# The start-up of a two-block style-modulated convolution and feed-forward kernel: composing steps in 32-row tiles, work moved between engines, and one shorter feed-forward piece

### What is the reference?

```python
def cond(x, style, weights, biases, mod_w, mod_b):      # x: 128 x 32 x 512, 4 layers
    out = x
    for i, typ in enumerate(('same', 'upsample', 'same', 'downsample')):
        s = style @ mod_w[i].T + mod_b[i]               # 128 x 32
        weight = SCALE * weights[i] * s[:, None, :, None]          # K = 3
        demod = rsqrt(sum(weight * weight, axis=(2, 3)) + EPS)
        weight = weight * demod[:, :, None, None]
        out = conv(out, weight, typ) + biases[i]        # up/down layers also blur with [1,3,3,1]
    return out

def ffn0(x, w_gate_up, w_down):                         # 512 -> 2 x 1376 -> 512
    gate_up = x @ w_gate_up.T
    return (silu(gate_up[..., :1376]) * gate_up[..., 1376:]) @ w_down.T

def ffn1(x, up, down, perm):                            # 16 heads of 32 channels
    t = gelu(heads(x[:, perm]) @ up) @ down
    return t[:, argsort(perm)]

x = x + ffn0(cond(x, cond_512, *L0), ...)
x = x + ffn1(cond(x, cond_512, *L1), ...)
```

### Which lines change?

It makes these changes. (1) The second-layer lifts are computed by TensorE: GpSimd spreads the coefficients over an identity (`spread_tables`), TensorE multiplies by the weights (`second_lifts`, `last_second_lifts`), ScalarE copies the results (`keep_lifts`). (2) The Newton step of the demodulation and the layer factors go from VectorE to GpSimd, the squaring of the weights from VectorE to ScalarE and GpSimd; the sums of layer 2 of block 0 have their own small operand; the square root reads PSUM directly. (3) In the steps, parts whose contraction has only 32 useful rows are issued as 32-row products, next to each other in different rows and banks, in place of 128-row ones padded with zeros: stage 0 has 4 products of two halves as before, but 2 of them with 32 rows; stage 1 has 2 products of 128 rows and 2 of 32 rows in place of 4 of 128; stage 2 has 2 of 128 and 2 of 32 in place of 4 of 128. VectorE writes one more copy (`h1c`) in stage 0. (4) The idle products before the steps are 6, 3, 1, 1 in place of 6, 3, 5. (5) The short piece is number 6 instead of the last; its 64 remaining second units hold their high and low weights side by side, so that it takes 12 + 8 = 20 gate and up products in place of 24, and VectorE adds the two halves. (6) Initial loads are merged and reordered. Below, lines are cut to the core.

```diff
 FF = 1376
-FCH = [(c, min(P, FF - c)) for c in range(0, FF, P)]
-NF = len(FCH)
+NF = math.ceil(FF / P)
+SHORT, SHORT_ROWS = 6, FF % P
+REST = P // 2
+FCH = [(P * c, P) for c in range(SHORT)] + [(P * SHORT, SHORT_ROWS)]
+FCH += [(P * c + SHORT_ROWS, P) for c in range(SHORT, NF - 1)]
...
+        lift_products = bank[3][:, 0:N_REACH * BLOCKS * CH].rearrange("p (a l o) -> p a l o", a=N_REACH, l=BLOCKS)
+        last_products = bank[7][:, 0:N_LAST * BLOCKS * CH].rearrange("p (a l o) -> p a l o", a=N_LAST, l=BLOCKS)
...
+        def second_lifts(pe, part):
+            pe.wait_ge(first_in, 16)
+            pe.wait_ge(spread_ready, part + 1)
+            for a in (range(AHEAD), range(AHEAD, N_REACH))[part]:
+                last = MM(lift_products[:, a].rearrange("p l o -> p (l o)"),
+                          spread[own_rows, a].rearrange("p q o -> p (q o)"), w2, start=True, stop=True)
+            if part == 1:
+                last.then_inc(products_ready, 1)
+        def last_second_lifts(pe):
+            pe.wait_ge(spread_ready, 3)
+            for a in range(N_LAST):
+                last = MM(last_products[KT * CH:P, a].rearrange("p l o -> p (l o)"), last_spread[own_rows, a], w2,
+                          start=True, stop=True)
+            last.then_inc(products_ready, 1)
+        def keep_lifts(act, L, which):
+            act.wait_ge(products_ready, which + 1)
+            act.wait_ge(lift2_padded, 2 * (L + 1))
+            if which == 0:
+                pairs = [(lift2a[L][:, slice(*REACH), :], lift_products[:, :, L, :])]
+            else:
+                by_last = last_products[KT * CH:P, :, L, :]
+                pairs = [(lift2b[L][:, slice(*LAST_REACH), :], by_last), (lift2c[L][:], by_last[:, KT - LAST_REACH[0]:])]
+            for dst, src in pairs:
+                nc.scalar.activation(dst, src, ACT.Copy).then_inc(sems[L].lift2, 1)
+        N_LIFT2 = 3
...
+        def square_weights(act):
+            act.wait_ge(style_in, 16)
+            own = slice(2 * CH, 3 * CH)
+            nc.scalar.activation(first_squares[own], wio[own, 0], ACT.Square).then_inc(weights_squared, 1)
+            act.wait_ge(weights_squared, 1)
+            nc.scalar.activation(wio, wio, ACT.Square).then_inc(weights_squared, 1)
...
+        def add_squares(pool):
+            pool.wait_ge(weights_squared, 2)
+            G.tensor_tensor(wide_sum[:], wio[:, :, 0, :], wio[:, :, 1, :], ALU.add).then_inc(squares_added, 1)
+            pool.wait_ge(squares_added, 1)
+            some, rest = (x.unsqueeze(2).to_broadcast([P, BLOCKS, J, CH]) for x in (wide_sum[:], wio[:, :, 2, :]))
+            G.tensor_tensor(wsq[:], some, rest, ALU.add).then_inc(squares_added, 1)
+        def style_root(act, b, first):
+            act.wait_ge(eps_ready, 1)
+            act.wait_ge(prods, 2 if first else 3)
+            src, dst = (b[:, 0:TB], first_dj[:]) if first else (by_layer(b), dj[:])
+            nc.scalar.activation(dst, src, ACT.Sqrt, bias=eps[:, 0:1]).then_inc(roots, 1)
+            to = first_va[:] if first else va[:]
+            nc.scalar.activation(to, src, ACT.Copy, bias=EPS).then_inc(summed, 1)
...
+        def demodulation(pool, block):
+            pool.wait_ge(inverse, block + 1)
+            pool.wait_ge(summed, 2)
+            v, y, t = (x[:, layers_of(block), :] for x in (va, dj, newton))
+            done = 3 * block
+            G.tensor_tensor(t, y, y, ALU.mult).then_inc(refined, 1)
+            pool.wait_ge(refined, done + 1)
+            G.tensor_tensor(t, t, v, ALU.mult).then_inc(refined, 1)
+            pool.wait_ge(refined, done + 2)
+            G.tensor_scalar(t, t, -0.5, 1.5, ALU.mult, ALU.add).then_inc(refined, 1)
+            pool.wait_ge(refined, done + 3)
+            G.tensor_tensor(y, y, t, ALU.mult).then_inc(demodulated, 1)
         def diagonal(pool, L):
-            pool.wait_ge(const_in, 16)
+            pool.wait_ge(first_in, 16)
...
-                reached = slice(0, TL - 1) if which == 0 else slice(2, TL)
-                n = reached.stop - reached.start
-                missing = lift[:, TL - 1:TL, :] if which == 0 else lift[:, 0:2, :]
-                link(G.memset(missing, 0.0), wait=False)
-                lift, part = lift[:, reached, :], lift2_part[p0:p0 + m, reached, :]
-                for k in range(KT):
-                    w = w2r[L][p0:p0 + m, k, :].unsqueeze(1).to_broadcast([m, n, CH])
-                    f = coef[p0:p0 + m, which, k, reached].unsqueeze(2).to_broadcast([m, n, CH])
-                    if k == 0:
-                        link(G.tensor_tensor(lift, w, f, ALU.mult))
-                    else:
-                        link(G.tensor_tensor(part, w, f, ALU.mult))
-                        link(G.tensor_tensor(lift, lift, part, ALU.add))
-        N_LIFT2 = 2 * 2 * KT
         def factor(L, f, r, hh=None):
...
                 pe.wait_ge(X.seed, hh + 1)
-                rows_in = FIRST_ROWS[L]
-                MM(a[:, 0:HN], lift1[L][rows_in, 0:P], seeds[L][rows_in, half], start=True, stop=True)
+                last = MM(a[:, 0:HN], lift1[L][0:KT * CH, 0:P], seeds[L][0:KT * CH, half], start=True, stop=True)
+                if L == 0:
+                    last.then_inc(first_made, 1)
             if st == 1:
                 pe.wait_ge(X.lift2, N_LIFT2)
-                pe.wait_ge(lift2_padded, L + 1)
-                la, lb = (x.rearrange("p a b -> p (a b)") for x in (lift2a[L][:], lift2w[L][:]))
-                for c0, at in ((0, 0), (3 * CH, HN)):
-                    MM(a[:, at:at + HN], la[:, c0:c0 + P], h1a[:, half], start=True, stop=False)
-                    last = MM(a[:, at:at + HN], lb[:, c0:c0 + P], seeds[L][:, half], start=False, stop=True)
+                la, lb, lc = (x.rearrange("p a b -> p (a b)") for x in (lift2a[L][:], lift2b[L], lift2c[L][:]))
+                if L == 1:
+                    pe.wait_ge(S.kept, len(STEPS) - 1 + hh)
+                elif hh == 1:
+                    pe.wait_ge(N.lift2, N_LIFT2)
+                b = second_bank(L, hh)
+                MM(a[:, 0:HN], la[:, 0:P], h1a[:, half], start=True, stop=False)
+                MM(b[:, 0:HN], la[:, KT * CH:KT * CH + P], h1a[:, half], start=True, stop=False)
+                MM(a[:, 0:HN], lb[:, 0:P], h1b[L][:, half], start=False, stop=True)
+                last = MM(b[:, 0:HN], lc, h1c[:, half], start=False, stop=True)
                 last.then_inc(X.lifted, 1)
             if st == 2:
...
-                MM(a[:, HN:2 * HN], lift3b[L][:, P:2 * P], h2b[:, half], start=False, stop=True)
-        SIDE_BY_SIDE = ((0, 2), (1, 0))
-        FIRST_ROWS = (slice(0, P), slice(0, KT * CH))
+                k = slice(CH, 2 * CH)
+                MM(a[0:CH, HN:2 * HN], lift3b[L][k, P:P + CH], h2b[k, half], start=False, stop=False)
+                k = slice(0, CH)
+                MM(b[last_rows(L, n), 0:HN], lift3a[L][k, P:P + CH], h2a[k, half], start=True, stop=True)
+                MM(a[:, 0:HN], lift3b[L][:, 0:P], h2b[:, half], start=False, stop=True).then_inc(X.lifted, 1)
...
-            half, own = slice(hh * HN, (hh + 1) * HN), last_rows(L, n)
-            if st == 0:
-                rows_in, whole = FIRST_ROWS[L], own.start == P - CH
-                last = MM(a[:, HN:2 * HN] if whole else a[own, HN:2 * HN],
-                          lift1[L][rows_in, CH if whole else P:P + CH], seeds[L][rows_in, half], start=True, stop=True)
-            else:
-                last = MM(b[own, 0:HN], lift3a[L][:, P:P + CH], h2a[:, half], start=True, stop=True)
-            last.then_inc(sems[L].lifted, 1)
+            hh, k = n, slice((KT - 1) * CH, KT * CH)
+            half = slice(hh * HN, (hh + 1) * HN)
+            MM(first_end(L, hh), lift1[L][k, P:P + CH], seeds[L][k, half], start=True, stop=True).then_inc(sems[L].lifted, 1)
...
+            if st == 0:
+                dve.wait_ge(second_factors, 1)
+            if st == 1:
+                dve.wait_ge(layer_factors, L + 1)
+            if st == 2:
+                dve.wait_ge(taps_cleared, 1)
             full, own = slice(0, P), last_rows(L, n)
-            tiles = {0: ((h1a, a, 0, full), (h1b[L], a, HN, own)), 1: ((h2a, a, 0, full), (h2b, a, HN, full)),
+            from_end = (bank[4], 0) if L == 0 else (a, HN)
+            tiles = {0: ((h1a, a, 0, full), (h1b[L], *from_end, own), (h1c, *from_end, own)), 1: ((h2a, a, 0, full), (h2b, second_bank(L, hh), 0, full)),
                      2: ((h3[:, 0, :], a, 0, full), (h3[:, 1, :], a, HN, full), (h3[0:CH, 2, :], b, 0, own))}[st]
             for dst, src, at, r in tiles:
+                if (L, st) == (0, 0) and dst is h1b[L]:
+                    dve.wait_ge(X.lifted, 2)
                 if st == 2:
                     last = V.tensor_tensor(dst[:, half], src[r, at:at + HN], last_scale[L][r, half], ALU.mult)
                 else:
...
-            return ((raw[:, c % RAWS, 0:n], up_part[:, c % UBUFS, 0:n]),
-                    (raw[0:m, c % RAWS, n:n + LEN], down_part[0:m, c % DBUFS, :]))
```

(153 more changed lines are left out.)

161 lines of the change are left out of this document (95 added, 66 removed).

### What did one profiled run look like?

How to read it: one execution, slowest core, us unless ns; L and a number is a source line. 1 busy time by engine, 2 the same in 40 slices (tenths; PEclk the granted TensorE clock), 3 DMA queues, 4 the chain that set the end, 5 groups by cost and what they waited for, 6 DMA issues and landing times.

```text
span 174.8 us, 2467 instructions; the slowest of 8 cores (173.3 to 174.8 us)
## 1 busy us (share of the span) xinstructions
PE 165.1 (94%) x928; PEld 133.9 (77%) x928; DVE 77.1 (44%) x196; ACT 52.2 (30%) x92; POOL 76.5 (44%) x85
## 2 busy tenths in 40 slices
PE   6599989999999999999999999999999999999980
PEld 6498658889788888888888888887788899976520
DVE  7767989156514421304040404324263385483550
ACT  6332295005214314417131313110600000527740
POOL 8487880009933484391625446960020000450053
PEclk9858999999999999999999999999999999999999
DMA  4589937844499975315030000000016437360023
GB/s 103 172 241 292 296 115 192 226 199 119 113 266 333 246 281 181 115 65 180 11 128 0 0 0 0 0 4 0 0 40 195 118 107 179 96 202 33 0 84 156
DMA packets 15243, 22.24 MB, mean 127 GB/s; under 512 B 1824, under 2 KB 10656, under 8 KB 14976
## 3 DMA queue, kind: packets, MB, share of 16 engines
q1 hardware_dynamic: 10912, 12.98, 25.4%
q10 hardware_dynamic: 3680, 7.01, 12.8%
q0 software_dynamic: 640, 2.10, 3.5%
HBM read 15.01 MB, written 3.15 MB: 104 GB/s over the span
## 4 chain that ended last, share of the span: by engine, by line
PE 85%; DVE 6%; DMA 2%; ACT 2%; issue 1%; POOLq 1%; POOL 1%; ACTq 0%; SPq 0%; DVEq 0%
PE bank L925 17%; PE bank L926 17%; PE bank L924 17%; PE bank L851 11%; PE bank L1151 5%; PE bank L657 3%; DMA style<-in_style 2%; PE bank L561 2%; PE bank L1166 2%; PE bank L562 2%; PE bank L1025 1%; ACT z_hi L872 1%; DVE taps L614 1%; PE bank L555 1%; PE bank L1182 1%
## 5 line engine op out<-in xcount | busy, mean ns | idle before, releaser
L920 POOL TENSOR_TENSOR u_lo<-raw,u_hi 128x1024 fp32r<-128x1024 f32 (+1 forms) x11 | 26.5, 2414 | 43.6 <-ACT d_hi L914 30.4
L1309 DVE TENSOR_TENSOR hid<-hid,bank 128x512 f32<-128x512 f32 (+1 forms) x11 | 7.6, 687 | 57.2 <-PE bank L926 57.2
L926 PE MATMUL bank<-z_hi,u_lo 128*128 128x512 f32 (+1 forms) x84 | 32.7, 390 | 0.0
L924 PE MATMUL bank<-z_hi,u_hi 128*128 128x512 f32 (+1 forms) x84 | 32.7, 389 | 0.0
L925 PE MATMUL bank<-z_lo,u_hi 128*128 128x512 f32 (+1 forms) x84 | 32.7, 389 | 0.0
L851 PE MATMUL bank<-taps,xin 128*126 128x128 f32 (+1 forms) x192 | 23.4, 275 | 0.0
L851 PEld LDWEIGHTS bank<-taps,xin 128*126 128x126 f32 (+1 forms) x192 | 22.4, 190 | 0.7 <-issue 0.4
L925 PEld LDWEIGHTS bank<-z_lo,u_hi 128*128 128x128 f32 (+1 forms) x84 | 15.6, 185 | 3.6
L924 PEld LDWEIGHTS bank<-z_hi,u_hi 128*128 128x128 f32 (+1 forms) x84 | 15.6, 185 | 3.5
L926 PEld LDWEIGHTS bank<-z_hi,u_lo 128*128 128x128 f32 (+1 forms) x84 | 15.6, 185 | 3.5
L1232 ACT ACTIVATE hid<-bank 128x512 f32<-128x512 f32 (+1 forms) x11 | 6.6, 598 | 37.9 <-PE bank L926 33.7
(11 more groups left out here) (163 smaller groups left out, 240.2 us busy)
## 6 DMA issues: line engine op xcount, KB each, us to landing
raw<-in_gu ACTq DMA_DIRECT2D x7, 512.0 KB, 5.2
raw<-in_dn ACTq DMA_DIRECT2D x7, 256.0 KB, 5.8
raw<-in_gu SPq DMA_DIRECT2D x3, 512.0 KB, 8.4
taps<-taps SPq DMA_DIRECT2D x8, 192.0 KB, 3.4
taps<-taps SPq DMA_DIRECT2D x4, 288.0 KB, 3.3
xin<-in_xc SPq DMA_DIRECT2D x1, 1024.0 KB, 7.8
res<-in_xr SPq DMA_DIRECT2D x1, 1024.0 KB, 5.4
x_rows<-res SPq DMA_DIRECT2D x4, 256.0 KB, 2.0
```

The costliest lines, as they stand in the source:

```text
L920: last = G.tensor_tensor(low, src, high.bitcast(F32), ALU.subtract)
L924: MM(dst, a_hi, b_hi, start=first, stop=False)
L926: return MM(dst, a_lo, b_hi, start=False, stop=final)
L1309: V.tensor_tensor(hid[0:m, c % 2, :], hid[0:m, c % 2, :], pair(c)[1][0:m, :], ALU.mult).then_inc(S.mul_done, 1)
```

### How long did it take before?

| what | value |
|---|---|
| device time, median of 3 runs | 176.68 us (176.61 to 177.24) |
| profiled execution | 176.62 us, span 174.8 us (slowest core) |
| TensorE (PE) busy | 165.1 us, 94% of the span |
| VectorE (DVE) / ScalarE (ACT) / GpSimd (POOL) busy | 77.1 / 52.2 / 76.5 us |
| first step of block 0 starts on TensorE | 11.17 us |
| first step of block 1 starts on TensorE | 22.39 us |
| convolution of block 0 starts | 31.67 us |
| first feed-forward product | 47.65 us |
| chain that ended last | PE 85%, DVE 6%, DMA 2%, ACT 2% |

### Faster or slower?

The edit cost 6.9% of the run time.

The changed kernel takes 189.67 us (median of 4 runs, 188.9 to 209.11; before in the same series 176.96 us, 176.61 to 177.42). The ratio is 1.0694, 95% interval 1.065 to 1.0738: it is 7% slower. (The 209.11 us run had four cores at a lower granted clock and is not in the ratio.)

What follows compares the result with a forecast made beforehand. TensorE, gapless from block 0's convolution until late, was taken as the bound: when that work may start and how much there is. 176.7 - 4.7 - 0.4 - 0.9 = 170.7, plus 0.6 for new waits: 171.3 us, range 169.3 to 173.8.

Steps and rivals of the forecast that it cites:

- the one on the start: Before the composing steps: earlier first sums and fewer idle products bring the first step some 1.2 us earlier, bounded by GpSimd.
- The term of the steps: Ahead of the convolution: 20 padded products per block become about 15 times, 3 us if all on the path, 1.5 counted.
- the danger: Shorter steps: TensorE gets gaps, half clock until past 20 us, GpSimd's longer list delays block 0 factors; 178 us, chance 0.03.
- First step some 1.2 us earlier: Start of the composing steps, at 11.38 us before: earlier first sums and fewer idle products save some 1.2 us.
- Convolution 4.7 us earlier: Start of block 0's convolution, at 31.74 us before: start, steps and middle together bring it 4.7 us earlier.
- 1.5 us from packing: Steps ahead of the convolution: two 32-row products run side by side; half of some 3 us counted, VectorE's scaling becoming the limit.
- 2 us from the middle: From 18 to 25 us: Newton step leaves VectorE, block 1's GpSimd matrix stops waiting behind the lifts; 2 us saved.
- Last step 0.4 us shorter: Behind the convolution: the last step saves 0.4 us.
- Four products fewer, 0.9 us: The pieces: four products fewer at about 0.23 us spacing give 0.9 us; VectorE's extra additions have two pieces of slack.
- the two small terms behind the convolution: Behind the convolution: 0.4 us from the last step and 0.9 us from four products fewer in the pieces.

### Why was the prediction wrong?

The forecast was 171.3 us, faster; the measured time is 189.67 us.

**The main cause.** On some of the eight cores TensorE stayed at its low clock (1.2 GHz) through nearly all the composing steps, in the profiled execution until 40 to 48 us, where the kernel before had every core at 2.4 GHz by 14.4 us. In that execution four cores did so and took 183.7 to 187.7 us, and the four others took 169.6 to 171.9 us. A product of 256 columns took 0.85 us on the first and 0.43 us on the second, and the convolution started at 44.10 us on core 0 and at 28.75 us on core 4. Of the 17.6 us between the ends of those two, 1.8 us were lost before the first step (11.03 and 9.25 us), 13.6 us in the steps up to the convolution (33.07 and 19.50 us) and 2.2 us in the convolution and behind it. In three other executions two to five cores were late, by different amounts, and the slowest ended at 187.0 to 188.0 us.

**What keeps it low are two parts of the change together.** Which cores come up at 5 to 6 us differs from execution to execution, and some that do fall again at 7 to 13 us, around short products and waits. In the kernel before, a low core was lifted in the five idle products of 128 rows ahead of the steps or in the steps of padded 128-row products. The change took four of those idle products away and made half of the steps' products 32-row ones. With the idle products alone put back the kernel took 176.04 us, with the padded rows alone put back 178.87 us, and with the idle products taken out of the old kernel 177.51 us (ratio 1.0027), where all eight cores began the steps low and all were up by 16.0 us. Each part alone does little harm; with both, the kernel takes 10.8 to 13.6 us more than with either one undone. The other parts of the change were in both of these variants of the changed kernel, so they do not do it by themselves. Four idle products of the same length on 32 rows and 32 output channels did not do what the full-size ones did (185.76 us), and eight full-size ones in the middle of the steps lifted every low core there or within 2 us behind, by 28.2 us (182.71 us). The Trainium skill, "TensorE: Matmul & The Clock Gate", section "What's actually happening", says that "the default state is throttled, and activity releases the throttle". The traces agree: every core starts low (the first twelve idle passes take 2.93 us, 0.24 us each, where ten at the high clock take 1.33 us) and rises only while it works. They also show a core that stayed low with TensorE busy for all 7.00 us from 18 to 25 us, so a full busy share in the profile did not by itself release it here.

**The step of the prediction that failed** is the one on the start, which took the clock's early history from one core of the kernel before, and took fewer idle products to be a plain saving. The term of the steps did the same with the padded rows. The prediction named the danger, as gaps between shorter steps and half clock until past 20 us, at 178 us and a chance of 3%. It was the right place with the wrong reason and size. There were hardly any gaps: on core 0 TensorE waited once, for 0.77 us, between 7 and 46 us. And it lasted to 40 to 48 us: on two of the four low cores nothing in the steps ended it, on the other two only the last ones did. The chance was far too small for eight cores of which the slowest counts. The trace before had the sign: four of its cores fell back to the low clock at about 7.5 us, two came up for the first time at 10 and 12 us, and two were up throughout from 5 and 6 us.

**The other steps** can be read only from cores at 2.4 GHz in both kernels: core 5 before, up from about 6 us, and core 4 of the changed kernel, up from about 5 us. First step and convolution, before and then after:

```profile
10.22 0.70 PE L555 MATMUL bank<-h,lifts 128*128 128x256 f32 x2 [0.70 <-DVE h L527]
...
30.79 2.92 PE L851 MATMUL bank<-taps,xin 128*128 128x128 f32 x24
```

```profile
9.25 1.13 PE L647 MATMUL bank<-h,lifts 96*128 96x256 f32 x4
...
28.75 2.81 PE L969 MATMUL bank<-taps,xin 128*128 128x128 f32 x24
```

- First step some 1.2 us earlier: it came 0.97 us earlier (10.22 to 9.25 us).
- Convolution 4.7 us earlier: it came 2.04 us earlier (30.79 to 28.75 us). Behind the first step 3.5 us were forecast, 1.5 us from packing and 2 us from the middle, and 1.07 us came (20.57 to 19.50 us). This term was too large, for two reasons. Packing saved next to nothing: one half of stage 1 took 1.69 us with two full products and a pair of 32-row ones (14.05 to 15.74 us), where four padded products had taken 1.73 us, as each full product there took 0.53 us from start to start instead of 0.43 us, and the pair 0.63 us. And taking the Newton step off VectorE could not give 2 us, as TensorE had been idle for only 2.00 us of this stretch; it is idle for 1.50 us now. The chain runs over TensorE up to 20.9 us and from there to 25.38 us mostly over VectorE, which now makes three writes of some 0.41 us per half for the kept results of stage 0 instead of two.
- Last step 0.4 us shorter: from the convolution to the first feed-forward product it took 15.40 us after 15.96 us, 0.56 us.
- Four products fewer, 0.9 us: from there to the end it took 125.85 us after 126.65 us, 0.80 us.

Together 3.4 us of span (173.4 to 170.0 us) where 5.4 us were forecast. So even with every core at the high clock the kernel would have gained less than was forecast; the two small terms behind the convolution were right. With idle products put back only 0.6% is left of the gain (ratio 0.9937), because the slowest of eight cores then still comes up at about 14 us and ends at some 174.5 us, or waits 2.16 us for its taps and falls back.

**Not settled:** why a given core comes up at 5 us in one execution and not in the next. In the changed kernel's trace the instructions up to there start at the same times on all cores to within 0.02 us (the first idle products at 1.04 us, the style products at 3.90 us, the next idle ones at 4.47 to 4.49 us), and no run here tells what differs.

### What carries over to other kernels?

Before idle products are removed or padded products packed into small tiles, look at when TensorE's clock rises on every core, by the length of a product of known size, and not only on the slowest core or by the clock column. Work that looks wasted may be what brings the engine to full clock, and two such savings can each be harmless and together cost more than all they save. Time a packed group from start to start before it is counted as a saving, and compare two kernels on cores at the same clock. With several cores the time is that of the unluckiest one, so keep a dense stretch of full-size products behind every phase that may begin low, and judge it by all cores of several executions.

### What did the runs show of the hardware that was not expected?

- A core can stay at 1.2 GHz for over 40 us with TensorE busy nearly throughout (core 0 of the changed kernel: 5.46 of 5.46 us, 7.00 of 7.00 us, 15.00 of 15.00 us in its windows from 7, 18 and 31 us on).
- The recorded clock read 1.00 in those windows, while every product took twice its time. On cores with a recorded fall it read 0.50 for the same lengths.
- Four more idle products of 128 columns ahead of the steps had every core up by 14.3 us when they had 128 rows and 128 output channels, and when they had 32 and 32, for the same time on the engine, they left one low core low, and two others that were up fell behind them, at about 13 us.
- Two 32-row products on different rows and banks start 0.00 to 0.01 us apart and run together at either clock (0.79 us each at 1.2 GHz, 0.48 us at 2.4 GHz).
- A pair of 32-row products is not free beside full ones: two full products and one pair took 1.69 us at 2.4 GHz, four padded products 1.73 us.
